# A linear-attention stage: values and state products as 64x64 quarters, outputs in two PSUM banks, a new order of stages

## The diff under test

Values and the products with the states are made in the four 64x64 quarters: heads 0 to 3 and heads 4 to 7 each with a product of its own, 64 rows deep, into a PSUM bank of its own. `vm` with its zeros goes; heads 0 to 3 are read straight from `sv`, heads 4 to 7 for the crossed halves from the new `crossed`, for which ScalarE makes two copies in place of four. The running state, which had a bank, stands behind the outputs in the first of their two banks. The scores of chunk c + 1 are made inside stage V of chunk c, between its state products and its values, so that S is left for chunk 0 alone; V waits for the copies of all sums ahead of it in the list (`SUMMED`). ORDER is a new list. The diff, cut to its core:

```diff
-        vm = sb("vm", [C, 2, 2, NC, 2, 4 * E1])
+        crossed = sb("crossed", [C, 2, NC, 4 * E1])
-        den = sb("den", [C, 2, SG, H])
+        den = sb("den", [C, 2, 2, SG * 4])
...
-        po = pb("po")
-        pst = pb("pst")
+        outs = ctx.enter_context(nc.psum_tensor("outs", [128, 2, 512], f32))
+        po, po_b = outs[:, 0, :], outs[:, 1, :]
+        p_state = po[:, SUMS:SUMS + H * E1]
-        p_xg, p_up, p_dn, p_small, p_dcum, p_cum = pa[0], [pa[1], ps[0], ps[1]], po, pst, pc[0], pc[1]
+        p_xg, p_up, p_dn, p_small, p_dcum, p_cum = pa[0], [pa[1], ps[0], ps[1]], po, po_b, pc[0], pc[1]
...
-        ORDER = [("C", "o0"), ("A", "sq"), ("A", "ts"), ("A", "conv0"), ("K", "dq0"), ("C", "o1"), ("A", "w"),
-                 ("C", "zg0"), ("C", "w0"), ("A", "win"), ("T", 0), ("C", "z0"), ("S", 0), ("A", "scale"),
-                 ("C", "w1"), ("C", "out"), ("C", "z1"), ("K", "dv"), ("T", 1), ("A", "h0"), ("C", "s0"),
-                 ("C", "s1"), ("C", "zq0"), ("A", "conv1"), ("A", "st0"), ("T", 2), ("C", "zq1"), ("A", "rl0"),
-                 ("A", "h1"), ("S", 1), ("V", 0), ("C", "zg1"), ("T", 3), ("A", "st1"), ("S", 2), ("A", "x"),
-                 ("T", 4), ("V", 1), ("C", "h20"), ("A", "hn0"), ("A", "hn1"), ("T", 5), ("A", "rl1"), ("K", "dq1"),
-                 ("C", "st0"), ("C", "h21"), ("V", 2), ("A", "hnT0"), ("A", "hnT1"), ("T", 6), ("S", 3),
-                 ("A", "q0"), ("A", "q1"), ("C", "st1"), ("T", 7), ("S", 4), ("D", 0), ("A", "k0"), ("A", "k1"),
-                 ("T", 8), ("C", "hn0"), ("C", "hn1"), ("C", "rows"), ("A", "fq0"), ("A", "fq1"), ("A", "fk0"),
-                 ("A", "fk1"), ("S", 5), ("A", "v0"), ("V", 3), ("V", 4), ("C", "t0"), ("T", 9), ("C", "t1"),
-                 ("A", "v1"), ("T", 10), ("A", "vs"), ("A", "hb"), ("C", "max"), ("C", "r"), ("A", "kt0"),
-                 ("A", "kt1"), ("C", "ex"), ("D", 1), ("V", 5), ("C", "rt"), ("C", "soft")]
+        ORDER = [("A", "sq"), ("A", "ts"), ("C", "o0"), ("A", "conv0"), ("K", "dq0"), ("C", "o1"), ("C", "w0"),
+                 ("A", "win"), ("C", "zq0"), ("A", "w"), ("C", "z0"), ("C", "zg0"), ("T", 0), ("S", 0), ("K", "dv"),
+                 ("A", "scale"), ("C", "z1"), ("C", "s0"), ("A", "h0"), ("C", "s1"), ("C", "zg1"), ("C", "w1"),
+                 ("C", "zq1"), ("A", "conv1"), ("A", "rl0"), ("A", "st0"), ("T", 1), ("A", "h1"), ("V", 0),
+                 ("T", 2), ("A", "st1"), ("T", 3), ("C", "h20"), ("V", 1), ("T", 4), ("A", "hn0"), ("A", "rl1"),
+                 ("A", "hn1"), ("C", "st0"), ("C", "h21"), ("T", 5), ("K", "dq1"), ("A", "hnT0"), ("A", "hnT1"),
+                 ("V", 2), ("A", "q0"), ("C", "out"), ("A", "q1"), ("D", 0), ("C", "st1"), ("T", 6), ("A", "k0"),
+                 ("A", "k1"), ("A", "fq0"), ("A", "x"), ("A", "fq1"), ("T", 7), ("V", 3), ("T", 8), ("C", "rows"),
+                 ("A", "fk0"), ("A", "v0"), ("T", 9), ("C", "hn0"), ("C", "hn1"), ("A", "fk1"), ("A", "v1"),
+                 ("C", "t0"), ("T", 10), ("A", "vs"), ("A", "kt0"), ("C", "t1"), ("V", 4), ("C", "r"), ("A", "hb"),
+                 ("A", "kt1"), ("C", "max"), ("V", 5), ("C", "ex"), ("C", "rt"), ("D", 1), ("C", "soft")]
+        SUMMED = {c: sum(stage == "T" for stage, _ in ORDER[:ORDER.index(("V", c))]) for c in range(NC)}
...
                         ins = eng.activation(qb[:, b.par, j, cols], f[:, b.par, 0, cols], ACT.Copy, scale=turn_of[:, j:j + 1])
                     ins.then_inc(S["qb_done"], 1)
                 if (stage, what) == ("K", "dv"):
-                    if first(b):
-                        eng.wait_ge(S["zero_done"], 2)
                     need(eng, "vs_done", b.count(1, 1))
                     need(eng, "o_ps", b.count(NC, NC, back=2))
-                    for g in range(2):
-                        for u in range(2):
-                            ins = eng.activation(vm[PLACE[u][g], b.par, u, :, g, :],
-                                                 sv[HC * u:HC * u + HC, b.par, :, 4 * g:4 * g + 4, :].rearrange("p c h e -> p c (h e)"),
-                                                 ACT.Copy)
+                    for u in range(2):
+                        ins = eng.activation(crossed[PLACE[u][1], b.par, :, :],
+                                             sv[HC * u:HC * u + HC, b.par, :, 4:8, :].rearrange("p c h e -> p c (h e)"),
+                                             ACT.Copy)
                     ins.then_inc(S["vm_done"], 1)
                 if stage == "C" and what in ("o0", "o1"):
                     half = int(what[-1])
...
+            def scores_of(b, c):
+                for u in range(2):
+                    n = c * C + u * HC
+                    for g in range(2):
+                        own, to = slice(64 * g, 64 * g + 64), PLACE[u][g]
+                        mm = eng.matmul(ps[u][to, 0:4 * HC], f[own, b.par, 1, n:n + HC],
+                                        qb[own, b.par, :, n:n + HC], start=True, stop=True)
+                mm.then_inc(S["s_ps"], 1)
+            def opens(c, u, g):
+                return g == 1 and c % SG == 0
+            def from_states(b, c):
+                at = c % SG * 4 * E1
+                for u in range(2):
+                    if 2 * c + u:
+                        for g in range(2):
+                            own = slice(64 * g, 64 * g + 64)
+                            mm = eng.matmul(outs[u * HC:(u + 1) * HC, g, at:at + 4 * E1],
+                                            f[own, b.par, 0, c * C + u * HC:c * C + (u + 1) * HC],
+                                            state[own, 2 * c + u, g * 4 * E1:(g + 1) * 4 * E1],
+                                            start=opens(c, u, g), stop=False, skip_group_check=True)
+                return mm
+            def from_values(b, c):
+                at = c % SG * 4 * E1
+                for j in range(4):
+                    for u in range(2):
+                        for g in range(2):
+                            keys = PLACE[u][g]
+                            values = sv[keys, b.par, c, j, :] if g == 0 else crossed[keys, b.par, c, j * E1:(j + 1) * E1]
+                            mm = eng.matmul(outs[u * HC:(u + 1) * HC, g, at + j * E1:at + (j + 1) * E1],
+                                            P[keys, c % 2, u, j, :], values,
+                                            start=(2 * c + u == 0 and j == 0 and opens(c, u, g)), stop=(j == 3), skip_group_check=True)
+                mm.then_inc(S["o_ps"], 1)
...
-                    c = what
-                    if c in (0, HALF[1][0]):
-                        need(eng, "qb_done", b.count(2, 2 if c else 1))
-                    if c == 0:
-                        need(eng, "f_done", b.count(4, 4))
-                    hold(eng, "p_done", b.count(NC, c))
-                    for u in range(2):
-                        n = c * C + u * HC
-                        for g in range(2):
-                            own, to = slice(64 * g, 64 * g + 64), PLACE[u][g]
-                            mm = eng.matmul(ps[u][to, 0:4 * HC], f[own, b.par, 1, n:n + HC],
-                                            qb[own, b.par, :, n:n + HC], start=True, stop=True)
-                    mm.then_inc(S["s_ps"], 1)
+                    need(eng, "qb_done", b.count(2, 1))
+                    need(eng, "f_done", b.count(4, 4))
+                    hold(eng, "p_done", b.count(NC, 0))
+                    scores_of(b, 0)
                 if stage == "T":
                     k = what
                     c, u = k // 2, k % 2
                     if k == 0:
                         need(eng, "kt_sb", b.count(4, 4))
                         need(eng, "vs_done", b.count(1, 1))
+                        need(eng, "o_done", b.count(2, 0))
                     need(eng, "state_done", b.count(TK, k))
                     if k == 2 * SG:
-                        eng.matmul(pst[:, 0:H * E1], ident[:, :], state[:, k, :], start=True, stop=False,
+                        need(eng, "o_done", b.count(2, 1))
+                        eng.matmul(p_state, ident[:, :], state[:, k, :], start=True, stop=False,
                                    skip_group_check=True)
-                    eng.matmul(pst[:, 0:H * E1], kt[:, b.par, c, u, :], sv[:, b.par, c, :, :].rearrange("p h e -> p (h e)"),
+                    eng.matmul(p_state, kt[:, b.par, c, u, :], sv[:, b.par, c, :, :].rearrange("p h e -> p (h e)"),
                                start=(k == 0), stop=True, skip_group_check=True).then_inc(S["st_ps"], 1)
                 if stage == "V":
                     c = what
                     if c == 0:
                         need(eng, "vm_done", b.count(1, 1))
-                        if first(b):
-                            eng.wait_ge(S["wqkv_sb"], 1)
-
                     if c % SG == 0:
                         need(eng, "o_done", b.count(2, c // SG))
-                    at = c % SG * H * E1
-                    need(eng, "state_done", b.count(TK, 2 * c + 1))
```

(60 more changed lines are left out.)

## The computation

```python
q = (jax.nn.elu(q) + 1.0) / jnp.sqrt(jnp.asarray(E, x.dtype))
k = jax.nn.elu(k) + 1.0
k_dec = k * decay_k
kv = jnp.einsum('blhe,blhf->blhef', k_dec, v)
memory = jnp.cumsum(kv, axis=1)
k_sum = jnp.cumsum(k_dec, axis=1)
q_dec = q * decay_q
num = jnp.einsum('blhe,blhef->blhf', q_dec, memory)
den = jnp.einsum('blhe,blhe->blh', q_dec, k_sum)[..., None] + DEN_EPS
out = (num / den).reshape(Bv, Lv, D)
```

## Where the time went without the edit

| what | value |
|---|---|
| time, median of 3 (range) | 943.06 us (941.16 to 952.73) |
| the profiled execution: its own time, its span | 937.45 us, 935.7 us |
| mean granted clock of the matrix engine | 0.907 of full speed |
| PE, PEld busy | 793.7 us (85%), 623.9 us (67%) |
| DVE, ACT, POOL busy | 618.2 us (66%), 505.8 us (54%), 401.0 us (43%) |
| values, L930: matmul passes, busy, mean of one | 1536, 62.8 us, 221 ns |
| scores, L893 | 768, 64.1 us, 403 ns |
| state sums, L906 | 352, 76.8 us, 300 ns |

### Its profile

One profiled execution on the slowest core, in us unless ns is written; L12 is line 12 of the kernel. 1 busy time (PEld: TensorE's weight loads), 2 busy tenths in 40 slices (PEclk: granted clock), 3 DMA queues, 4 the chain that ended last, 5 costly groups with the idle time before them and its releaser, 6 DMA issues. The chain is left out here.

```text
span 935.7 us, 24241 instructions
## 1 busy us (share of the span) xinstructions
PE 793.7 (85%) x8156; PEld 623.9 (67%) x8156; DVE 618.2 (66%) x2233; ACT 505.8 (54%) x1074; POOL 401.0 (43%) x430
## 2 busy tenths in 40 slices
PE   4999999999999999999995347888889887888871
PEld 4687778777887778877864225657667665766661
DVE  4578888898888888898886474665555554533320
ACT  2667668777777677777674452543444443422320
POOL 6122332223221332123222002565776677678884
PEclk9999999999999999999999555877997798899996
DMA  3001111212021111212021102333443343344432
GB/s 115 2 2 48 61 39 49 64 42 63 21 63 58 48 50 35 63 42 63 21 64 39 40 2 79 64 66 55 81 72 68 68 74 75 71 81 76 90 46 22
DMA packets 70502, 51.02 MB, mean 55 GB/s; under 512 B 10240, under 2 KB 66816, under 8 KB 70432
## 3 DMA queue, kind: packets, MB, share of 16 engines
q1 hardware_dynamic: 50976, 36.37, 13.1%
q0 software_dynamic: 19456, 13.74, 10.3%
HBM read 29.84 MB, written 20.23 MB: 54 GB/s over the span
## 5 line engine op out<-in xcount | busy, mean ns | idle before, releaser
L623 POOL DMA_INDIRECT out_dram<-tqk,idx x96 | 155.3, 1618 | 65.9 <-DVE tqk L1509 31.6
L613 POOL DMA_INDIRECT f<-token_rows,idx x96 | 97.1, 1011 | 51.9 <-issue 42.2
L839 PE MATMUL pa<-wc,xT 128*128 128x128 f32 x768 | 103.4, 278 | 7.2 <-DMA wc<-in_L_tok_kernel_dram 6.0
L563 POOL TENSOR_TENSOR wnorm<-wnorm,expo 128x6 f32<-128x6 f32 x16 | 21.2, 1322 | 203.6 <-DVE wnorm L1160 175.7
L839 PEld LDWEIGHTS pa<-wc,xT 128*128 128x128 f32 x768 | 95.1, 195 | 7.4 <-issue 7.4
L1048 PE MATMUL po<-qb 114*128 114x128 f32 (+1 forms) x576 | 85.7, 307 | 0.8 <-ACT qb L784 0.8
L906 PE MATMUL pst<-sv,kt 128*128 128x136 f32 x352 | 76.8, 300 | 7.4 <-DVE state L1261 7.4
L1048 PEld LDWEIGHTS po<-qb 114*128 114x128 f32 (+1 forms) x576 | 78.4, 213 | 1.7 <-issue 1.4
L906 PEld LDWEIGHTS pst<-sv,kt 128*128 128x128 f32 x352 | 55.6, 191 | 25.4 <-DVE state L1261 15.5
L1247 DVE TENSOR_TENSOR P<-scores,causal 128x512 f32<-128x512 f32 x96 | 65.9, 687 | 4.5 <-PE po L930 2.4
L704 ACT ACTIVATE qb<-f,turn_of 128x384 f32<-128x384 f32 x128 | 67.8, 601 | 0.0
(11 more groups left out here) (243 smaller groups left out, 1926.1 us busy)
## 6 DMA issues: line engine op xcount, KB each, us to landing
token_rows<-row SPq DMA_DIRECT2D x16, 480.0 KB, 3.0
xT<-in_x_cols_dram SPq DMA_DIRECT2D x17, 388.0 KB, 3.4
out_dram<-h SPq DMA_DIRECT2D x16, 384.0 KB, 3.1
spare<-in_L_ffn_W_up_dram SPq DMA_DIRECT2D x32, 170.5 KB
qb<-in_L_ffn_W_down_dram SPq DMA_DIRECT2D x32, 114.0 KB
xr<-in_x_rows_dram SPq DMA_DIRECT2D x17, 192.0 KB, 2.7
qb<-in_L_ffn_W_down_dram SPq DMA_DIRECT2D x32, 56.5 KB
f<-token_rows,idx POOLq DMA_INDIRECT x96
```

The source lines that it names most:

```text
L613: eng.indirect_dma_start(out=xg[0:n, e.par, t, :], out_offset=None, in_=rows[:, :], in_offset=bass.IndirectOffsetOnAxis(ap=idx[0:n, e.slot ...
L623: eng.indirect_dma_start(out=out_rows, out_offset=bass.IndirectOffsetOnAxis(ap=idx[0:n, e.slot, t:t + 1], axis=0), in_=yw[0:n, e.par, t, : ...
L839: eng.matmul(dst, xT[:, b.par, a:a + C], wc[:, t, :], start=(t == 0), stop=False)
```

## Forecast, written ahead of the run

The matrix engine, 97.45 of 100 us busy, was taken to bound the batch loop; 2.5 us idle against 1 to 2 us saved was put at net 1 to 1.5 us a batch, 15 to 24 in all: 960 us, range 915 to 995.

## Measured

The edit cost 13.5% of the run time.

The changed kernel takes 1072.6 us (median of 10, 1064.0 to 1075.6) where the kernel before takes 942.5 (median of 10): 1.135 times as long, 95% interval 1.130 to 1.140, so 13.5% slower.

What follows compares the result with a forecast made beforehand.

Steps and rivals of the forecast that it cites:

- slower as the likeliest side: Whole kernel: chances of 0.44 for slower, 0.33 for faster, 0.23 for within 2%.
- The quarters overlap, and a chunk gets 0.15 to 0.3 us cheaper: Batch loop, matrix engine: overlapping quarters and fewer array-shape switches save perhaps 0.15 to 0.3 us of 1.30 a chunk.
- At least 0.5 us idle in front of five stages, 2.5 us a batch: Batch loop: five stages wait for a sum's copy with nothing between, at least 0.5 us idle each, 2.5 a batch.
- Net about 1 to 1.5 us a batch: Batch loop: idle time less savings makes each batch about 1 to 1.5 us longer, 15 to 24 us in all.
- Nothing on the size of the loop: Turns of the batch loop: the prediction has no term for added instructions or their fetching.
- The second half of the program does not change: Program behind the sixteen batches: no change in time.

## Looking back

### Why the prediction was right or wrong

The change makes values and state products in 64x64 quarters, puts the running state into a bank of the outputs and takes a new list. Forecast were 960 us, in 915 to 995, with slower as the likeliest side; measured were 1072.6 against 942.5. The side was right, the size was missed sevenfold: 130 us where 17 were forecast.

The main cause is idle time of the matrix engine in front of the values stages, and the half clock that comes with the idle time, once a batch. A stage V now waits until VectorE has copied out every sum ahead of it, since the sums lie in the bank that V writes, and the scores, which could fill that wait, lie behind it. With full products, an own bank for the state and no added instructions, the list and these waits alone, with the scores ahead of the wait, took 995.4 us (one execution), and with the scores moved behind the wait, and nothing else, 1081.7 us.

- **The quarters overlap, and a chunk gets 0.15 to 0.3 us cheaper**: right in the order of the change. One values stage with its states and the next scores takes 1.14 us, where 1.0 to 1.15 had been forecast, against 1.30; full products take 1.56 in the same order, and 1.41 with the scores ahead of both. (The 1.30 took the values at 0.43 us, which holds only where another stage of their kind follows; else they take 0.54.) An estimate from 1.56 and 1.14 is 40 us for six chunks and 16 batches. The run pair agrees: 1081.7 us with full products, 1033.3 with quarters and the loop written out, same list and order of the scores (they differ in the loop and in the bank of the state as well, so 48 us is not the quarters' alone). With the scores ahead of the wait it is the other way: 1022.3 us with quarters and the loop written out, 995.4 with full products, since the values then wait 0.2 us for the state products and a chunk takes 1.66 us against 1.41, and the clock fell in every batch. The Trainium skill, TensorEngine Tiling (Array Packing), Key Properties, says that different tiles of the array can load weights and multiply at the same time; the trace agrees, with 32 passes in about 0.5 us.
- **At least 0.5 us idle in front of five stages, 2.5 us a batch**: right as a bound on the total, too small as a term of the sum. The trace shows 1.03, 0.39, 1.20, 0.39, 0.65 and 0.58 us, 4.2 in all, and 3.8 in the next batch: two of the five are below 0.5, and the 0.65, ahead of V2, was not among them. The term was worked out from the start of a sum to the end of its copy, 0.92 us; where VectorE had statistics of other stages to do first, the stage behind it could start only 1.7 us after the sum did.
- **"Net about 1 to 1.5 us a batch"**, the idle time less the savings: here the prediction failed. (Its own terms, 2.5 us less 1 to 2, give 0.5 to 1.5; that is not what it missed by.) It priced idle time as idle time. The batch grew by 8.6 us. The waits are about 4.0 of its time, against 0.6 in the kernel before; the turns of the loop, below, are 2.4 a batch; and about 5, an estimate from some 10 us at half clock, are work done at that clock, all of it less what the quarters save. In each batch from the second on the granted clock goes from 1.00 to 0.50 behind the second or third wait and mostly stays there for about 10 us, so that the first q products take 2.92 us instead of 1.56. With full products and waits of 0.4 us, in every second batch one of 0.74, about 2.2 us a batch, the clock stayed at 1.00 but for one fall, and the loss was 50 us; with waits of up to 1.35 us, about 3.8 us a batch, the clock went to half in all batches but two, and the loss was 141 us. The Trainium skill, TensorE: Matmul & The Clock Gate, A second HAM failure mode, tells of short idle times between groups of matmuls, frequent enough to let the clock fall again and again; this case's trace agrees, since no single wait ahead of these falls is above 1.35 us.
- **Nothing on the size of the loop**: missed; the forecast put it at nothing. The matrix engine makes 23% more passes over the whole program (10044 against 8156), all of the added ones in the batch loop, and at each of the loop's five turns it now stands 3.1 us in no wait that the profile shows; the packets that load instructions go from 41 to 91. Written out, the kernel takes 1033.3 us, 39 us less, has no such gap and still loads 82 packets. 15 us of the 39 are the five gaps and about 14 the half clock behind them, an estimate from the convolution passes that follow (213 ns apart, against 111). About 7 of the rest are half clock behind the waits, which lasts 6.8 us in place of 10.2 in five batches of the kernel written out and in one of the kernel with the loop. That the engine stands for instructions at a turn is inferred from the gap, which the kernel before with fewer passes does not have. The Trainium skill, Runtime: NRT & Kernel Launch, Instruction fetch mechanics, says that TensorE holds 2048 instructions and that a taken branch to a target outside the fetched window stops execution until it is loaded; the gaps at the turns agree, and that they go when the loop is written out; the number of instructions was not tested.
- **The second half of the program does not change**: right. 129 of the 132 us stand in the batch loop.

The parts in a row, from medians of runs made at different times: 942 for the kernel before, 50 more for the list and the waits with the scores in the gap, 86 for the scores behind the wait (idle time and half clock), 48 less with the quarters and no turn of the loop, 39 more for the turns, 1069. (They are differences along one chain of runs, so that they add up is no test of them.) Open is the quarters' own share in the low clock. With them, the loop written out and the scores put ahead of the wait, the clock still fell in every batch, mostly for 3.4 or 6.8 us, in one of them behind 1.5 us of idle time in 6; among full products it held behind 1.6 in 6, and fell once behind waits of 0.76 and 0.39 us, where it held behind 0.74 and 0.39 in other batches. So the length of the waits alone does not tell in which batch the clock falls, and a share of the quarters is likely, but not shown; the clock falls without them too.

### What to carry to other kernels

On an engine that is 97% busy, a wait can cost well over its own length, as several short ones close together can bring the clock to half for microseconds after them: here 1.6 us more of idle time a batch, 26 us over 16 batches, came with 86 us more. So put independent work between a sum and the stage that waits for its copy, and look for it before cheaper products. Price cheaper products in the order in which they will stand: a chunk in quarters took 1.14 us with the scores between state products and values, and 1.66 with the scores ahead. Two things in one PSUM bank tie the writer of one to the reader of the other: count that wait before merging banks. And look at what added instructions do at the turn of a loop; a gap there that waits for nothing the profile shows is the sign. More packets of instruction loading alone are not: written out, the kernel loaded twice as many as before and had no gap.

### What the runs showed of the hardware

- The granted clock went from 1.00 to 0.50 behind three waits of 1.03, 0.39 and 1.20 us (quarters) and of 1.33, 0.39 and 1.01 us (full products), each within some 6 us. The same waits do not always end alike: behind 1.00 and 0.39 us it fell in some batches of full products and, with 1.01 us more, stayed at 1.00 in another; with waits of 0.4 us, the first of them up to 0.74, it stayed there, but for one fall behind 0.76 and 0.39 us.
- In 64x64 quarters, 32 passes of 17 columns with their weight loads took about 0.5 us, 15 ns apart, where 16 passes of 34 columns in 128x64 halves were 27 ns apart: twice the passes in hardly more time. Where they had to wait for the state products into the same banks, with no scores between, 0.2 us of idle time a chunk came on top.
- With a loop body that had grown by about 240 matmul passes over two batches, the matrix engine stood 3.1 us at each turn, where it had not stood before; with the same passes written out it did not stand.
